# Norm sums of two encoders: part of the accumulating DMAs becomes VectorE passes

## The diff under test

In the first half, pairs 1 to 5 are still added by DMA and pairs 6 and 7 by two `tensor_tensor` passes of VectorE each; in the second half pairs 1 to 3 by DMA and 4 to 7 by VectorE. VectorE begins once the DMAs of that half have all landed. Some pairs move to other items: pair 5 of the first half from M6's item 1 to 2; in the second half pair 3 from item 2 to 3, 5 from item 5 to 4, and 7 from item 7 to 6. The matmuls of the sums wait for VectorE's passes in place of the DMAs.

```diff
-        STATS_AT = [{..., (0, M6, 0): (4,), (0, M6, 1): (5,), (0, M6, 4): (6,), (0, M6, 6): (7,)},
-                    {(0, M3, 7): (0,), (1, M2, 0): (1,), (1, M2, 1): (2,), (1, M2, 2): (3,), (1, M2, 4): (4,), (1, M2, 5): (5,),
-                     (1, M2, 6): (6,), (1, M2, 7): (7,)}]
+        STATS_AT = [{..., (0, M6, 0): (4,), (0, M6, 2): (5,), (0, M6, 4): (6,), (0, M6, 6): (7,)},
+                    {(0, M3, 7): (0,), (1, M2, 0): (1,), (1, M2, 1): (2,), (1, M2, 3): (3,), (1, M2, 4): (4, 5), (1, M2, 6): (6, 7)}]
+        BY_DMA = (5, 3)
+        def dma_adds(n):
+            return n // 2 * sum(BY_DMA) + n % 2 * BY_DMA[0]
+        def vector_adds(n):
+            return 14 * n - 2 * dma_adds(n)
...
@@ GpSimd, stats: the DMAs
-                if not j:
+                if not j or j > BY_DMA[half]:
                     return
...
@@ ScalarE, square: its buffer (one of two) is free again
+                elif j - 2 > BY_DMA[half]:
+                    act.wait_ge(late_added, vector_adds(n) + 2 * (j - 2 - BY_DMA[half]))
                 elif j > 2:
-                    act.wait_ge(tile_added[1], 16 * (7 * n + j - 2))
+                    act.wait_ge(tile_added[1], 16 * (dma_adds(n) + j - 2))
...
@@ VectorE, new; called in each item after the evictions and ahead of that half's normalise
+            def late_stats(g, half, j):
+                acc, acc2, sq, _, _ = norm_temps(g, half)
+                n = norm_number(g, half)
+                if not j or j <= BY_DMA[half]:
+                    return
+                if BY_DMA[half] and j == BY_DMA[half] + 1:
+                    for which in range(2):
+                        dve.wait_ge(tile_added[which], 16 * dma_adds(n + 1))
+                name, kp = STATS[half][j]
+                p = {"C21": M4, "C11": M7, "C12": M3, "C22": M3}[name]
+                dve.wait_ge(ev_dve, dves(g, p, kp // 2, kp % 2 * 2 + 1))
+                done = vector_adds(n) + 2 * (j - 1 - BY_DMA[half])
+                dve.wait_ge(sq_done, 9 * n + j + 2)
+                if done:
+                    dve.wait_ge(late_added, done)
+                nc.vector.tensor_tensor(acc, acc, two(g, name, kp), ALU.add).then_inc(late_added, 1)
+                nc.vector.tensor_tensor(acc2, acc2, sq[j % 2], ALU.add).then_inc(late_added, 1)
...
@@ TensorE, statistics
-                for which in range(2):
-                    pe.wait_ge(tile_added[which], 16 * 7 * (n + 1))
+                pe.wait_ge(late_added, vector_adds(n + 1))
```

More of the change, by code:

```diff
@@ L89, in encoders @@
         tile_added = [sem(f"tile_added{i}") for i in range(2)]
+        late_added = sem("late_added")
         c_landed, const_set = sem("c_landed"), sem("const_set")
@@ L204, in encoders @@
                  [("C12", 0), ("C22", 0), ("C12", 1), ("C22", 1), ("C12", 2), ("C22", 2), ("C12", 3), ("C22", 3)]]
-        STATS_AT = [{(0, M7, 3): (0,), (0, M7, 4): (1,), (0, M7, 5): (2,), (0, M7, 7): (3,), (0, M6, 0): (4,), (0, M6, 1): (5,),
+        STATS_AT = [{(0, M7, 3): (0,), (0, M7, 4): (1,), (0, M7, 5): (2,), (0, M7, 7): (3,), (0, M6, 0): (4,), (0, M6, 2): (5,),
                      (0, M6, 4): (6,), (0, M6, 6): (7,)},
-                    {(0, M3, 7): (0,), (1, M2, 0): (1,), (1, M2, 1): (2,), (1, M2, 2): (3,), (1, M2, 4): (4,), (1, M2, 5): (5,),
-                     (1, M2, 6): (6,), (1, M2, 7): (7,)}]
+                    {(0, M3, 7): (0,), (1, M2, 0): (1,), (1, M2, 1): (2,), (1, M2, 3): (3,), (1, M2, 4): (4, 5), (1, M2, 6): (6, 7)}]
[4 more added lines that the diff above has]
+            return 14 * n - 2 * dma_adds(n)
         STAT_MM = [(0, M6, 7), (1, M2, 7)]
@@ L395, in stats @@
                 else:
-                    pool.wait_ge(tile_added[0], 16 * (7 * n + j - 1))
+                    pool.wait_ge(tile_added[0], 16 * (dma_adds(n) + j - 1))
                 final(g, half, j)
@@ L399, in stats @@
                 if j > 1:
-                    pool.wait_ge(tile_added[1], 16 * (7 * n + j - 1))
+                    pool.wait_ge(tile_added[1], 16 * (dma_adds(n) + j - 1))
                 pool.wait_ge(sq_done, 9 * n + j + 2)
@@ L624, in _ @@
                 for half in range(2):
+                    for first, js in relative(g, p, i, STATS_AT[half]):
+                        for j in js:
+                            late_stats(first, half, j)
                     for first, _ in relative(g, p, i, {ROOT_AT[half]: 0}):
```

## The computation

```python
def _ln(x, g, b):
    m = x.mean(-1, keepdims=True)
    v = ((x - m) ** 2).mean(-1, keepdims=True)
    return (x - m) / jnp.sqrt(v + 1e-05) * g + b
def enc(W1, b1, g, be, W2, b2):            # x: 1024 x 2048, W1, W2: 2048 x 2048
    h = jax.nn.gelu(_ln(x @ W1.T + b1, g, be), approximate=False)
    return (h @ W2.T + b2).reshape(Bsz, N, D)
sr = enc(er_W1, ...)
si = enc(ei_W1, ...)
...                                        # projections, attention, superposition, tower
```

## The kernel as it stood

| | |
|---|---|
| measured time, median of 3 | 3157.28 us (3154.75 to 3157.66) |
| the profiled execution's own time | 3155.54 us |
| its span | 3153.7 us |
| TensorE matmuls (PE) busy | 2805.9 us, 89% of the span |
| VectorE (DVE) busy | 1881.8 us, 60% |
| ScalarE (ACT) busy | 1096.1 us, 35% |
| GpSimd (POOL) busy | 700.8 us, 22% |
| encoders' matmuls, TensorE busy in 0 to 1345 us | 1252.6 us |

### One profiled run, no edit

One profiled execution on the slowest core, in us unless ns is written; L12 is line 12 of the kernel. 1 busy time (PEld: TensorE's weight loads), 2 busy tenths in 40 slices (PEclk: granted clock), 3 DMA queues, 4 the chain that ended last, 5 costly groups with the idle time before them and its releaser, 6 DMA issues. The chain is left out here.

```text
span 3153.7 us, 34400 instructions
## 1 busy us (share of the span) xinstructions
PE 2805.9 (89%) x12152; PEld 2287.2 (73%) x12152; DVE 1881.8 (60%) x2547; ACT 1096.1 (35%) x1567; POOL 700.8 (22%) x704
## 2 busy tenths in 40 slices
PE   7998899999989799899999976999978777767788
PEld 6886678888867688678888865777756666656666
DVE  5456656653557558441123218899837999999254
ACT  3433543234334542131211112423433333333344
POOL 1112313021122221000000000111135666666100
PEclk9999999999999899999999988999989998878899
DMA  8987969887897697454333349999651111122431
GB/s 277 217 227 212 217 159 248 280 251 171 222 267 174 153 255 228 127 220 172 133 133 147 145 150 209 227 207 232 160 174 37 37 47 40 40 88 96 149 107 45
DMA packets 215268, 526.73 MB, mean 167 GB/s; under 512 B 21426, under 2 KB 89010, under 8 KB 201076
## 3 DMA queue, kind: packets, MB, share of 16 engines
q1 hardware_dynamic: 179040, 376.05, 38.0%
q0 software_dynamic: 28912, 101.01, 17.0%
q10 hardware_dynamic: 7204, 48.24, 3.7%
HBM read 372.15 MB, written 98.57 MB: 149 GB/s over the span
## 5 line engine op out<-in xcount | busy, mean ns | idle before, releaser
L51 PE MATMUL enc_acc<-enc_b_hi,enc_w_hi 128*128 128x512 f32 x1792 | 705.2, 394 | 44.1 <-DVE enc_block L582 23.1
L52 PE MATMUL enc_acc<-enc_b_lo,enc_w_hi 128*128 128x512 f32 x1792 | 701.4, 391 | 0.0
L53 PE MATMUL enc_acc<-enc_b_hi,enc_w_lo 128*128 128x512 f32 x1792 | 701.1, 391 | 0.0
L564 DVE TENSOR_TENSOR enc_w_lo<-enc_w_raw,enc_w_hi 128x1024 fp32r<-128x1024 f32 x224 | 297.0, 1326 | 429.6 <-ACT enc_w_hi L446 429.6
L446 ACT ACTIVATE enc_w_hi<-enc_w_raw 128x1024 fp32r<-128x1024 f32 x224 | 236.6, 1057 | 616.7 <-PE enc_acc L53 469.0
L51 PEld LDWEIGHTS enc_acc<-enc_b_hi,enc_w_hi 128*128 128x128 f32 x1792 | 339.2, 189 | 121.0 <-issue 45.6
L52 PEld LDWEIGHTS enc_acc<-enc_b_lo,enc_w_hi 128*128 128x128 f32 x1792 | 339.4, 189 | 71.1 <-issue 1.0
L53 PEld LDWEIGHTS enc_acc<-enc_b_hi,enc_w_lo 128*128 128x128 f32 x1792 | 339.0, 189 | 70.8
L51 PE MATMUL sup_bank<-sup_w_hi,sup_a_hi 128*128 128x512 f32 x512 | 220.1, 430 | 115.6 <-POOL sup_a_lo L1351 93.3
L51 PE MATMUL proj_acc<-proj_s_hi,proj_w_hi 128*128 128x512 f32 x512 | 200.2, 391 | 19.9 <-DVE proj_s_lo L800 19.4
L416 POOL DMA_DIRECT2D enc_w_raw<-in_w_enc x88 | 77.4, 895 | 631.8 <-DMA enc_w_raw<-in_w_enc 629.0
(11 more groups left out here) (189 smaller groups left out, 5053.4 us busy)
## 6 DMA issues: line engine op xcount, KB each, us to landing
enc_w_raw<-in_w_enc SPq DMA_DIRECT2D x296, 512.0 KB, 6.0
enc_block<-enc_block POOLq DMA_DIRECT2D x104, 512.0 KB, 10.8
enc_w_raw<-in_w_enc POOLq DMA_DIRECT2D x88, 512.0 KB, 7.7
qkv<-proj_stage_d SPq DMA_DIRECT2D x32, 1024.0 KB, 3.9
attn_kk<-qkv SPq DMA_DIRECT2D x64, 512.0 KB, 16.8
qkv<-proj_stage_a ACTq DMA_DIRECT2D x24, 1024.0 KB, 3.9
proj_s_raw<-s SPq DMA_DIRECT2D x18, 1024.0 KB, 7.5
sup_a_raw<-attn SPq DMA_DIRECT2D x68, 256.0 KB, 3.2
```

Of the source, the lines that this page charges most:

```text
L51: nc.tensor.matmul(out, ah, bh, start=first, stop=False)
L52: nc.tensor.matmul(out, ah, bl, start=False, stop=False)
L53: return nc.tensor.matmul(out, al, bh, start=False, stop=last)
L564: nc.vector.tensor_tensor(w_lo[:, n % WS], in_slot(raw_index(g, p, i)), w_hi[:, n % WS].bitcast(F32), ALU.subtract).then_inc(w_lo_done, 1)
```

## Forecast, written ahead of the run

TensorE was taken to bound the encoders, about the first 1345 us, but for stalls around the norm sums; 3157.3 - 25 (second half) - 3 (first half) = about 3129 us, range 3116 to 3144.

## Measured

About level: a run takes 0.36% less time than it did.

The changed kernel takes 3144.34 us (median of 7, 3143.19 to 3147.6) against 3157.23 us (median of 7): 12.9 us less, a ratio of 0.9964 with a 95% interval of 0.9952 to 0.9975. It is faster, as forecast, but by less than half of the 28 us forecast, and 0.3 us above the top of the range.

The account below looks back on a forecast made before the run.

Parts of the forecast that it names:

- the wait at the matmuls would vanish: Second half's ones-matmuls: TensorE's wait for the accumulating DMAs, 31.3 us in two, vanishes as VectorE's last passes end near 388 us.
- The granted clock: Second half's eight ones-matmuls: 3.59 us undisturbed, 5.67 and 6.37 us behind the wait because the clock has fallen.
- the second half would gain about 12.5 us for each encoder: Second half's norm sums: 17.4 us of wait and slowed matmuls saved, less 5 us of later eviction; 25 us in all.
- the 5 us by which an earlier eviction, and TensorE's stall on it, would slip: Second half: subtraction pass and eviction, at 366.9 us before, come some 5 us later; TensorE's earlier stall grows as much.
- The forecast's own rival: VectorE, waiting in order for the last DMA, then eight passes, delays evictions and weight halves over 18 us per encoder; 3166 us; slower 0.04.
- the first half would gain 3 us from four fewer transfers: First half, where weight loads are late: four fewer transfers help, gaining 1 to 2 us per encoder, 3 in all.
- four passes fill that idle time: First half: four added VectorE passes (4.9 us) fill time VectorE idles for late weights, 3.39 us.

## Looking back

### Why the prediction was right in its direction and wrong in its size

The kernel became 12.9 us faster (3157.23 to 3144.34 us) because TensorE no longer waits 31.3 us for the chain of accumulating DMAs at the matmuls of the second half's sums. More than half of that came back as waits for VectorE: those for its evictions (the passes that add a finished product in PSUM into a tile) and for its low-half passes (which make the low halves of the weights) grew by 22.7 us. Below, "the second half" is the stretch from the start of the first half's sums to the first product matmul behind the second half's sums, in both encoders, and "the first half" is the rest up to the last of these; each such number is of one traced execution, and the two traces differ by 11 us in all, where the medians differ by 12.9.

- **That the wait at the matmuls would vanish: right.** It was 15.3 and 15.9 us, and is none; those matmuls take 3.59 us where they took 5.67 and 6.37 us behind the wait. The granted clock, too, was as the forecast had it: 0.66 of full speed in 401 to 407 us before, after that wait, a mean between the two levels of 1.2 and 2.4 GHz, and 1.00 in 395 to 400 us now.
- **That the second half would gain about 12.5 us for each encoder (17.4 us for the wait and the slowed matmuls, less 5), 25 in all: mis-sized.** It gained 8.9 and 8.1 us, 17.0. The term that failed is the 5 us by which an earlier eviction, and TensorE's stall on it, would slip. In the first encoder TensorE's wait there went from 2.95 to 12.6 us and the eviction came 9.6 us later, counted from the sums of the first half. Three things were missing. The sum left out the low-half pass of 1.2 us that stands between the added passes and the eviction. The added passes were to start when the third pair's DMA landed, and that was taken to be as fast as before, 9.1 us from its issue to the next one (358.04 to 367.14 us); in the changed kernel it landed 11.0 us after its issue, and 11 to 11.6 us in the other runs in which VectorE stood waiting for it. And GpSimd's subtractions delayed the square that the first added pass needs to about the same time, and held that pass itself for 2.40 us.
- **That order is the main cause there is shown by two runs.** With the wait and the first four passes, and the squares for them, put one item later, behind the eviction, the second half gained 25.4 us in the trace, about the forecast's 25, and the kernel took 3136.9 us. With all the passes added to the second half narrowed to 8 of 512 columns, and nothing moved, it gained 24.8 us and the kernel took 3137.0 us. Cutting GpSimd's subtractions to 16 elements a partition in both kernels instead left the second half's gain at 18.1 us: VectorE then stood idle 6.4 and 7.9 us for the same DMA, and the eviction was still 6.5 us late. So GpSimd alone isn't the reason there. The forecast's own rival, VectorE held in order by the wait and its passes, is thus what happened, at 9.6 us for the first encoder and not at over 18.
- **That the first half would gain 3 us from four fewer transfers: wrong, it lost 6.0 us in the traces.** The step that failed is "four passes fill that idle time": the sum took VectorE's idle time for late weights as all that mattered there and had no term for GpSimd. The two pairs of DMAs had also kept GpSimd's four subtractions of the next product's operands apart. Without them these run in one piece of 9.5 us, a VectorE pass of 1.2 us lasts 10.9 us beside it, and TensorE's wait in that stretch of the first encoder is 12.0 us in one, where it was 9.8 us in three. With GpSimd made to wait for the two squares as before, and no other edit, the first half took 826.0 us against 831.7 in the changed kernel and 825.7 in the kernel before, and the whole kernel 3137.5 us (3135.73 to 3140.07), with no run as slow as the changed kernel's fastest. With the subtractions cut to 16 elements a partition in both kernels, the first halves differ by 0.9 us. So the loss goes with GpSimd's subtractions. Its size is less sure. With all pairs of the first half back on DMAs the first half still took 831.9 us, as a pair of subtractions then fell on one pass for 6.5 us; up to the first sums that kernel's instructions are those of the kernel before, and the two traces are 3.3 us apart there. How much of the 6.0 us the change caused, and how much lay in where the subtractions fell, stays open. The 3 us of gain did not come even with GpSimd spaced so; VectorE's idle time for weights from 195 to 295 us was 24.4 us before and 22.0 us then.

The Trainium skill, page "SBUF — State Buffer", section "Who interferes with whom", states this rule: a VectorE instruction with two SBUF inputs contends with a GpSimd instruction that reads SBUF, one with at most one SBUF input, outside the 2-port modes, does not, and the one that comes second is blocked for the whole instruction of the other. As to which passes are held the trace agrees: the low-half pass lasted 10.9 us beside 9.5 us of subtractions, while evictions, which read PSUM and one SBUF operand, kept their 0.68 us in the midst of a subtraction. As to how long, the trace has more than one instruction: the low-half pass was held through four subtractions in a row, which take 2.35 to 3.44 us each. The same page says that the order of issue decides who blocks. The rows don't show that: passes held long start just ahead of the subtractions (253.55 against 253.88 us in the changed kernel) as well as just behind them (918.03 against 917.68 us in the kernel before).

The two errors are of like size in the traces: 25 - 17.0 = 8.0 us in the second half, 3 + 6.0 = 9.0 in the first, of which GpSimd's waits for the squares gave back 5.7. The two remedies, the later passes and these waits, were not run together.

### What to carry to other kernels

Before work is taken off an engine's queue, ask what its waits were keeping apart: a DMA that GpSimd waits for also spaces the GpSimd passes behind it, and in one piece these can hold VectorE for their whole length. When work goes to an engine that runs in order, write down what stands behind it in its list, and put the wait and the passes behind the instruction that the bottleneck needs next. A duration taken from before, such as a DMA's landing, is a guess after the change; give it a margin when an in-order engine is to wait for it.

### What was not expected of the hardware

In the kernel before, GpSimd's 32 subtractions cost far more than their place off the critical path suggests: cut to 16 elements a partition they gave back 14.5 us (3158.96 to 3144.49 us). In the two traces, 11.2 us apart, that is 7.6 us in the first-half parts and 2.6 us in the second-half parts, and 3.9 us of the former is TensorE waiting less in the first 195 us (16.6 to 12.7 us), where four subtractions stand at the start of the program.

What two adjacent subtractions of the first half cost depends on where they fall: the longest VectorE pass beside them took 2.36 us in the first encoder of the kernel before and 5.69 us in its second, 3.25 us in the kernel in which GpSimd waits for the squares, 6.47 us in the kernel with the second half alone changed. Why the third pair's DMA landed some 2 us later after its issue than before (11.0 us in both encoders of the changed kernel, 8.8 and 9.0 us before) stayed open.
